# Plain segment sums: one signal in four steps, sixteen sums in four PSUM banks, one-hots seven steps ahead

**Profiler page.** One profiled execution on the slowest core, in us unless ns is written; L12 is line 12 of the kernel. 1 busy time (PEld: TensorE's weight loads), 2 busy tenths in 40 slices (PEclk: granted clock), 3 DMA queues, 4 the chain that ended last, 5 costly groups with the idle time before them and its releaser, 6 DMA issues.

```text
span 7716.0 us, 108038 instructions
## 1 busy us (share of the span) xinstructions
PE 3883.6 (50%) x24700; PEld 3162.8 (41%) x24701; DVE 3162.1 (41%) x8046; ACT 1117.6 (14%) x2521; POOL 4494.4 (58%) x4563
## 2 busy tenths in 40 slices
PE   0233333233323355555548868852332334888887
PEld 0223233232323345454447867742232332444444
DVE  4111223121213655555568888871121233333335
ACT  0000000000000322222233343330000002111112
POOL 4676675666665455555534534536766655666663
PEclk9765566555556666767669989975555566555555
DMA  3111111111111233333326757741111111111111
GB/s 92 45 46 45 44 46 51 47 45 46 44 45 37 94 115 117 117 118 115 116 101 218 228 175 222 226 139 46 46 44 46 44 37 49 45 45 45 44 44 36
DMA packets 355393, 637.50 MB, mean 83 GB/s; under 512 B 85805, under 2 KB 120762, under 8 KB 354826
## 3 DMA queue, kind: packets, MB, share of 16 engines
q0 software_dynamic: 127936, 263.97, 12.0%
q10 hardware_dynamic: 105408, 191.94, 7.8%
q1 hardware_dynamic: 121994, 181.04, 6.9%
HBM read 500.81 MB, written 135.79 MB: 83 GB/s over the span
## 4 chain that ended last, share of the span: by engine, by line
another core or an unknown queue 39%; PE 23%; issue 13%; DVE 12%; DVEq 5%; DMA 4%; ACT 2%; ACTq 1%; POOL 1%; SPq 0%; POOLq 0%
PE ps_sum L656 12%; PE ps_u L708 5%; PE ps_u L656 4%; DMA hots<-hot_rows 4%; DVE zu L1235 3%; PE ps_u L689 3%; DVEq L253 1%; DVE acc L1057 1%; DVEq L1057 1%; DVE logit L1244 1%; DVE onehot L1043 1%; ACT hots L854 1%; DVE psums L1207 1%; ACT onehot L864 1%
## 5 line engine op out<-in xcount | busy, mean ns | idle before, releaser
L575 POOL DMA_INDIRECT u_parts<-table,rows_idx x3136 | 3108.5, 991 | 1674.7 <-issue 922.7
L656 PE MATMUL ps_sum<-msg,onehot 128*128 128x128 f32 x7808 | 1493.0, 351 | 37.9 <-POOL msg L333 20.3
L656 PEld LDWEIGHTS ps_sum<-msg,onehot 128*128 128x128 f32 x7808 | 1294.7, 251 | 445.7 <-issue 339.0
L656 PE MATMUL ps_sum<-u_parts,onehot 128*128 x2928 | 568.9, 362 | 1316.4 <-issue 461.7
L1057 DVE TENSOR_TENSOR acc<-ps_sum,acc 128x128 f32 x1342 | 384.3, 286 | 1999.2 <-remote 1397.4
L689 PE MATMUL ps_u<-u_parts,hots 128*128 x8784 | 765.5, 240 | 806.2 <-ACT hots L854 300.4
L575 POOL DMA_INDIRECT ring<-table,rows_idx x784 | 779.4, 994 | 672.2 <-SPq L443 372.7
L656 PE MATMUL ps_u<-u_parts,onehot 128*128 x2928 | 552.3, 355 | 1133.9 <-issue 587.5
L656 PEld LDWEIGHTS ps_sum<-u_parts,onehot 128*128 128x128 f32 x2928 | 506.8, 263 | 1372.8 <-issue 1371.5
L1043 DVE SCALAR_TENSOR_TENSOR onehot<-dst,minus_row,iota 128x512 f32<-128x512 f32 x1220 | 919.4, 754 | 266.6 <-issue 229.0
L689 PEld LDWEIGHTS ps_u<-u_parts,hots 128*128 128x128 bf16 x8784 | 624.2, 106 | 928.0 <-issue 895.6
(11 more groups left out here) (150 smaller groups left out, 2247.9 us busy)
## 6 DMA issues: line engine op xcount, KB each, us to landing
hots<-hot_rows ACTq DMA_DIRECT2D x488, 256.0 KB, 3.4
ring<-z_rows SPq DMA_DIRECT2D x392, 256.0 KB, 3.6
hot_rows<-hots ACTq DMA_DIRECT2D x244, 256.0 KB
u_parts<-table,rows_idx POOLq DMA_INDIRECT x3136
z_rows<-ring SPq DMA_DIRECT2D x196, 256.0 KB
ring<-table,rows_idx POOLq DMA_INDIRECT x784
table<-acc SPq DMA_DIRECT2D x9, 1024.0 KB, 5.1
x<-in_x SPq DMA_DIRECT2D x1, 3328.0 KB, 11.7
```

The source lines that it names most:

```text
L575: nc.gpsimd.indirect_dma_start(out=slot(p, j)[:, t * P:(t + 1) * P], out_offset=None, in_=tables[p], in_offset=bass.IndirectOffsetOnAxis(a ...
L656: last = nc.tensor.matmul(sums[k % len(sums)][:, 0:P], lhsT=onehot[:, k % HOTS, t, :], rhs=rows(t), start=(t == 0), stop=(t == TILES - 1))
```

**Old kernel.**

- median time: 7719.9 us
- lowest and highest of three: 7713.03 and 7725.1 us
- profiled execution: 7717.84 us, span 7716.0 us
- GpSimd busy: 4494.4 us (58%)
- TensorE busy: 3883.6 us (50%)
- VectorE busy: 3162.1 us (41%)
- mean granted TensorE clock: 0.665 of full speed

**Computes.**

```python
def gcn_conv(x, src, dst, W, b, n_nodes):          # used twice: passes CONV1 and CONV2
    ...
    h = x @ W
    msg = h[src] * norm[:, None]
    out = jax.ops.segment_sum(msg, dst, num_segments=n_nodes)
    return out + b

def _L2_gnn_ref(feature, src, dst, W, b):          # pass MEAN
    msg_sum = jax.ops.segment_sum(feature[src], dst, num_segments=n)
    ...
    mean = msg_sum / deg_safe[:, None]
    h = jnp.where((deg > 0)[:, None], mean, feature)
    return jax.nn.relu(h @ W + b)

h = jnp.maximum(_layernorm(x), 0.0); x = x + _L0_gnn_ref(h, ...)   # CONV1, CONV2
h = jnp.maximum(_layernorm(x), 0.0); x = x + _L1_gnn_ref(h, ...)   # CAPS1, CAPS2, CAPS3
h = jnp.maximum(_layernorm(x), 0.0); x = x + _L2_gnn_ref(h, ...)   # MEAN
h = jnp.maximum(_layernorm(x), 0.0); x = x + _L3_gnn_ref(h, ...)   # EDGE
```

**Modification.** In the three plain passes TensorE raises `step_summed` by four after every fourth step rather than by one after each. The four banks that held one sum each now hold four sums of 128 columns each, so 16 sums are in flight; TensorE waits for free sums once in four steps. The one-hots have eight buffers, four in `onehot` and four in `ring`, which the plain passes don't use, and VectorE makes them seven steps ahead of the addition where it was three. The loops of these passes on TensorE and VectorE are unrolled 16 times where they were 4 times, with 20 steps ahead of the loop on TensorE. The other four passes compute as before. The diff:

```diff
--- before.py
+++ after.py
@@ -29,6 +29,8 @@
 UNROLL = 4
 LONG = 12
 HOTS = 4
+QUAD = 4
+PLAIN_HOTS = 2 * QUAD
 CAPS = 8
 CAP_DIM = P // CAPS
 LN_EPS = 1e-5
@@ -39,6 +41,7 @@
 
 CONV1, CONV2, CAPS1, CAPS2, CAPS3, MEAN, EDGE = range(7)
 PASSES = range(7)
+PLAIN = (CONV1, CONV2, MEAN)
 GATHERS = (CONV1, CONV2, CAPS1, MEAN, EDGE)
 SLOTS = {CONV1: FAR, CONV2: FAR, CAPS1: RING, CAPS2: RING, CAPS3: RING, MEAN: FAR, EDGE: FAR}
 
@@ -158,8 +161,8 @@
         ps_b = psum("ps_b", [P, TILES * P])
 
 
-        plain_sums = (ps_sum[0], ps_sum[1], ps_u[0], ps_u[1])
-        assert UNROLL % len(plain_sums) == 0 and HOTS >= len(plain_sums)
+        quad_sums = (ps_sum[0], ps_sum[1], ps_u[0], ps_u[1])
+        IN_BANKS = len(quad_sums) * QUAD
 
 
         node_tp = (ps_a, ps_u[0])
@@ -261,6 +264,9 @@
         def block_of(s, chunk):
             return ((s + 0) - chunk).with_bounds(min_val=0, max_val=BLOCKS - 1)
 
+        def quad_sum(k):
+            return quad_sums[k // QUAD % len(quad_sums)][:, k % QUAD * P:(k % QUAD + 1) * P]
+
         def ring_at(chunk, p=CAPS1):
             return (chunk % SLOTS[p]) * (TILES * P)
 
@@ -309,25 +315,30 @@
                 return values[c]
             return [Step(s0, k, at) for k in range(n)]
 
-        def over_steps(eng, engine, body, lag, unroll=UNROLL):
-
-
-
-            def rounds(s0, first, n):
-                chunks = chunks_of(engine, s0 if first else s0 - UNROLL, n if first else UNROLL + n)
-                off = 0 if first else UNROLL
+        def over_steps(eng, engine, body, lag, unroll=UNROLL, fixed=1):
+
+
+
+            window = UNROLL * max(1, math.ceil(lag / UNROLL))
+
+            def rounds(s0, k0, n, back):
+                chunks = chunks_of(engine, s0 - back if back else s0, back + n)
                 for k, s in enumerate(steps_from(eng, s0, n)):
-                    body(s, k, lambda d, k=k: chunks[off + k - d], lambda d, k=k: not first or k >= d)
-            assert (STEPS - UNROLL) % unroll == 0
-            rounds(0, True, UNROLL)
-            with eng.Fori(0, (STEPS - UNROLL) // unroll) as g:
-                rounds(g * unroll + UNROLL, False, unroll)
+                    body(s, k0 + k, lambda d, k=k: chunks[back + k - d], lambda d, s=s: not s.fixed or s + 0 >= d)
+            heads = next(n for n in range(max(fixed, window // UNROLL), STEPS) if (STEPS - n * UNROLL) % unroll == 0)
+            for head in range(heads):
+                rounds(head * UNROLL, head * UNROLL, UNROLL, min(head * UNROLL, window))
+            with eng.Fori(0, (STEPS - heads * UNROLL) // unroll) as g:
+                rounds(g * unroll + heads * UNROLL, heads * UNROLL, unroll, window)
             if lag:
-                chunks = chunks_of(engine, STEPS - UNROLL, UNROLL)
+                chunks = chunks_of(engine, STEPS - window, window)
                 for k, s in enumerate(steps_from(eng, STEPS, lag)):
-                    body(s, k, lambda d, k=k: chunks[UNROLL + k - d], lambda d, k=k: d > k)
+                    body(s, STEPS + k, lambda d, k=k: chunks[window + k - d], lambda d, k=k: d > k)
 
         assert GROUPS % 2 == 1 and UNROLL % HOTS == 0
+
+        plain_hots = [onehot[:, i, :, :] for i in range(HOTS)] + \
+            [ring[:, i, :].rearrange("p (t f) -> p t f", f=P) for i in range(PLAIN_HOTS - HOTS)]
 
         def message(eng, buf, chunk, shares):
             return eng.tensor_tensor(
@@ -647,13 +658,13 @@
                     multiply(q * 2 + 1, 1)
                 multiply(GROUPS - 1, 0)
 
-            def sum_step(s, k, p, rows, sums=ps_sum):
+            def sum_step(s, k, p, rows):
 
                 pe.wait_ge(hot_ready, s + (1 + STEPS * p))
-                if not (s.fixed and s + STEPS * p < len(sums)):
-                    pe.wait_ge(step_added, s + (STEPS * p + 1 - len(sums)))
+                if not (s.fixed and s + STEPS * p < 2):
+                    pe.wait_ge(step_added, s + (STEPS * p - 1))
                 for t in range(TILES):
-                    last = nc.tensor.matmul(sums[k % len(sums)][:, 0:P], lhsT=onehot[:, k % HOTS, t, :],
+                    last = nc.tensor.matmul(ps_sum[k % 2][:, 0:P], lhsT=onehot[:, k % HOTS, t, :],
                                             rhs=rows(t), start=(t == 0), stop=(t == TILES - 1))
                 last.then_inc(step_summed, 1)
 
@@ -661,8 +672,16 @@
                 def body(s, k, chunk, have):
                     pe.wait_ge(landed, in_range(chunk(0)) + (1 + CHUNKS * p))
                     rows = ring_of(p)[:, ds(ring_at(chunk(0), p), TILES * P)]
-                    sum_step(s, k, p, lambda t: rows[:, t * P:(t + 1) * P], plain_sums)
-                over_steps(pe, ENGINE.PE, body, 0)
+                    pe.wait_ge(hot_ready, s + (1 + STEPS * p))
+                    if k % QUAD == 0 and not (s.fixed and s + STEPS * p < IN_BANKS):
+                        pe.wait_ge(step_added, s + (STEPS * p + QUAD - IN_BANKS))
+                    for t in range(TILES):
+                        last = nc.tensor.matmul(quad_sum(k), lhsT=plain_hots[k % PLAIN_HOTS][:, t, :],
+                                                rhs=rows[:, t * P:(t + 1) * P],
+                                                start=(t == 0), stop=(t == TILES - 1))
+                    if k % QUAD == QUAD - 1:
+                        last.then_inc(step_summed, QUAD)
+                over_steps(pe, ENGINE.PE, body, 0, PLAIN_HOTS * 2, IN_BANKS // UNROLL + 1)
 
             def caps_pass(n, p):
                 G = STEPS * p
@@ -1038,15 +1057,16 @@
             def hot(s, k, chunk, p):
 
                 row0 = s + 0
-                if not (s.fixed and s + STEPS * p < HOTS):
-                    dve.wait_ge(step_summed, s + (STEPS * p + 1 - HOTS))
-                V.scalar_tensor_tensor(out=onehot[:, k % HOTS, :, :],
+                places = plain_hots if p in PLAIN else plain_hots[:HOTS]
+                if not (s.fixed and s + STEPS * p < len(places)):
+                    dve.wait_ge(step_summed, s + (STEPS * p + 1 - len(places)))
+                V.scalar_tensor_tensor(out=places[k % len(places)],
                                        in0=per_row(dst[:, ds(chunk * TILES, TILES)], [P, TILES, P]),
                                        scalar=minus_row0[:, ds(row0, 1)],
                                        in1=iota[:, 0:P].unsqueeze(1).to_broadcast([P, TILES, P]),
                                        op0=ALU.add, op1=ALU.is_equal).then_inc(hot_ready, 1)
 
-            def add_step(s, k, chunk, p, sums=ps_sum):
+            def add_step(s, k, chunk, p, sums=None):
                 place = block_of(s, chunk) * P
                 if not s.fixed:
                     place = dve.snap(place)
@@ -1054,18 +1074,19 @@
                 dve.wait_ge(step_summed, s + (STEPS * p + 1))
                 if not (s.fixed and s + STEPS * p == 0):
                     dve.wait_ge(step_added, s + STEPS * p)
-                V.tensor_tensor(acc_flat[:, at], sums[k % len(sums)][:, 0:P], acc_flat[:, at], ALU.add)\
+                V.tensor_tensor(acc_flat[:, at], ps_sum[k % 2][:, 0:P] if sums is None else sums(k), acc_flat[:, at],
+                                ALU.add)\
                  .then_inc(step_added, 1)
 
             def plain_pass(p):
-                ahead = len(plain_sums) - 1
+                ahead = PLAIN_HOTS - 1
 
                 def body(s, k, chunk, have):
                     if have(0):
                         hot(s, k, chunk(0), p)
                     if have(ahead):
-                        add_step(s.back(ahead), k - ahead, chunk(ahead), p, plain_sums)
-                over_steps(dve, ENGINE.DVE, body, ahead)
+                        add_step(s.back(ahead), k - ahead, chunk(ahead), p, quad_sum)
+                over_steps(dve, ENGINE.DVE, body, ahead, PLAIN_HOTS * 2)
                 dve.wait_ge(step_added, STEPS * (p + 1))
```

**Outcome.** The kernel needs nearly the same time, 0.24% less.

The changed kernel takes 7699.78 us (median of 17, 7687.26 to 7713.98), the kernel before in the same sessions 7717.03 us (median of 17). The ratio is 0.9976, with a 95% interval of 0.9968 to 0.9983: 17 us between the medians, 0.24% faster. The profiled execution has a span of 7696.6 us.

A forecast was written before the change was run, and what follows sets the result against it. Gathers on GpSimd were taken to bound the plain passes, 1113 us each, with only slot waits within reach. From 7720 us, 20 us off for faster catching up and 10 us added for late signals gave 7710 us, range 7640 to 7765 us.

The forecast's parts named there:

- the 20 us that the prediction took off: Plain passes: deeper one-hots and sums let TensorE catch up faster after late rows, half of 13 us a pass, 20 us over three.
- the 10 us that it added: Bursts and pass ends: slots freed up to three steps later, up to seven additions after the last signal; 10 us in all.
- the gathers on GpSimd set the pace: Plain passes: each gather costs GpSimd 1.42 us with issue and slot waiting; 784 of them make 1113 us a pass.
- cheaper products remove nothing from this path: Plain passes: products and one-hots wait for rows, so making them cheaper removes nothing from the gathers' path.
- 86% of SyncE's waiting before a slot was freed: SyncE's waits behind the slot wait: 280.0 us ended by something unknown, taken for the landing of rows.
- 13 us a pass: TensorE's share, 14%, of the 97 us a pass that gathers wait for slots; it ended 43.8 us of SyncE's waits.
- The prediction's other case: 21 slot releases ended by TensorE come one or two steps later, GpSimd stops: some 50 us, 7770 us; slower by over 0.2%: 0.27.

**Why the prediction was right in its time and wrong in its reasons.**

Forecast were 7710 us, in a range of 7640 to 7765 us, with 0.38 for faster by over 0.2%; measured were 7699.78 us and 0.24% faster (0.17 to 0.32%, so that it is over 0.2% is likely and not certain). The kernel is faster because the loops of the plain passes turn 14 times a pass (15 with the loops alone) instead of 60 on TensorE and VectorE. With nothing but these loops lengthened, the kernel stood at 0.9979 of before (0.9970 to 0.9988), and the whole change at 0.9976. The time came near by luck: neither the 20 us that the prediction took off nor the 10 us that it added shows in a run, and the loop turns, which bring the gain, were not in its sum.

- **What bounds the pass.** The prediction said that the gathers on GpSimd set the pace, 1.42 us each, 1113 us a pass. That held: the three plain passes took 1133 to 1139 us from first gather to last before and 1128 to 1135 us after, and a gather cost the same. It also said that cheaper products remove nothing from this path. That failed: with one tile of the four multiplied in each step of the plain passes, a single run of the changed kernel took 7606.7 us, 93 us less.
- **What the slots wait for.** The prediction put 86% of SyncE's waiting before a slot was freed down to the landing of rows, because the profile knew no releaser for it, and left TensorE 13 us a pass. This step failed. The waits were at the line that waits for TensorE's sums; the line that waits for rows had none in 600 us of the kernel before and next to none in the changed kernel (15.5 us, against 260.5 and 14.7 us). With a 1.8 us pause after each chunk's gathers all of SyncE's waits became waits for rows, and GpSimd's stops of up to 10.7 us went. So not the rows but late sums hold the slots for most of the some 120 us a pass, and behind them stand queues that slow to one instruction in 0.70 us while gathers run without a break. SyncE's own queue is one of them: with one tile of four multiplied it waited for only 57 us of 600, and GpSimd still stood for slots for 268 us in the three passes, where it had stood for 349. How much is TensorE's and how much SyncE's is open.
- **What catches up faster.** The prediction gave 20 us to deeper one-hots and sums, because products would no longer alternate with VectorE. This step failed too, though its size came near. With the loops lengthened and four one-hots, four sums and a signal after each step kept, the gain was all there; with the longer loops and the eight one-hots, but one sum a bank and a signal after each step, it was 0.9978. The loop turns were not in the sum at all: 1.10 us of VectorE for each, 0.59 us of it loading registers. TensorE's loop alone gave 0.9991 (0.9982 to 1.0000), VectorE's alone 0.9992 (0.9984 to 1.0001).
- **What late signals cost.** The prediction took 10 us for slots freed up to three steps late and for additions at the end. None of it shows: with a signal after each step and four sums in place of one signal in four and sixteen sums, the time was the same within about 0.1%. A cost of the late signal that the larger number of sums makes good is not excluded.
- **The way to a slower kernel.** The prediction's other case was that the slot releases that TensorE ended, 21 in 600 us, would each come later and stop GpSimd, 50 us in all. It did not happen: GpSimd stood for slots for 349 us in the three passes, where it had stood for 381.

Not settled is why TensorE's loop turn pays. Four more waits a step, 1464 more instructions in its queue, cost 11 us (4 to 18). By that price the 540 instructions that the longer loop saves bring 4 us (1 to 7) of the about 7 us (0 to 14) that it gains. Its register load (0.59 us a turn) in the catching up may be the rest; no run took either out by itself.

**What to carry to other kernels.**

An idle time without a known releaser isn't a DMA by default: look at which line it stands before and what that line waits for, and at whether another line waits for the DMA. Where a pass runs in bursts, the turn of a loop that loads registers lies between the steps of the burst, and a longer loop is the cheap first thing to try, before deeper buffers. When a change has several parts and brings two in a thousand, run the plainest part alone: here it was the whole. And before a price is taken from added instructions, count them in the trace: here four waits became two instructions.

**What the hardware showed unexpectedly.**

While GpSimd issued indirect gathers one per 1.25 us without a break, the queues of TensorE and SyncE fell to one instruction in 0.70 us or a multiple of it; TensorE started 14 matmuls in 37 us. With one tile of four multiplied VectorE's queue did so too: 1334 of its small instructions took over 0.5 us in the three passes, where it was 16 in the changed kernel. After GpSimd stopped, it took TensorE some 4 us to start speeding up and some 7 to 8 us to be at 38 matmuls in 6 us. With a mean of 1.66 us from gather to gather (1304 us for 784, a 1.8 us pause after each four) none of this was seen. What the queues and the gathers share was not found, and as every execution here was recorded by the profiler, it isn't shown either that the queues slow without the recording. The granted clock was at its lower level, 1.2 GHz, both in the slow stretch (0.50 of full speed from 720 to 757 us) and in the first fast matmuls after it (0.50 from 765.9 to 768.5 us), so the clock is not the cause.

A gather took 0.94 us with VectorE idle and 1.42 us in the catching up, with VectorE making one-hots. In all traces no gather of the plain passes without a one-hot beside it took over 0.98 us, also beside matmuls; with one it took up to 1.48 us. The Trainium skill says in "SBUF — State Buffer", Who interferes with whom, that a DMA issued by GpSimd that seems stalled by VectorE is short of time on the shared port for its descriptors. The 1.42 us agree with it; no run here shows the port itself.

The register load of a loop turn on VectorE grew with the number of values: 0.60 us for 8, 1.35 us for 20, 1.60 us for 24. On TensorE it was 0.59 us for 8 and 1.36 us for 20.
